# Attention scores computed twice, once with keys on the partitions; maxima over one PSUM bank at a time, exponentials over two banks

### What is the reference?

```python
def _L0_attn_ref(x, Wq, Wkv, Wout, bout, Wg, bg, lq1, lk1, lq2, lk2, ln_gamma, ln_beta):
    ...
    q = q.reshape(b, n, 2 * H, DH).transpose(0, 2, 1, 3) * scale
    k = k.reshape(b, n, 2 * H, DH).transpose(0, 2, 1, 3)
    v = v.reshape(b, n, H, 2 * DH).transpose(0, 2, 1, 3)
    dots = jnp.einsum('bhid,bhjd->bhij', q, k)
    attn = jax.nn.softmax(dots, axis=-1)
    lam = lam1 - lam2 + LAMBDA_INIT
    attn = attn.reshape(b, H, 2, n, n)
    attn = attn[:, :, 0] - lam * attn[:, :, 1]
    out = jnp.einsum('bhij,bhjd->bhid', attn, v)
    mu = jnp.mean(out, axis=-1, keepdims=True)
    var = jnp.var(out, axis=-1, keepdims=True)
    out = (out - mu) * jax.lax.rsqrt(var + LN_EPS) * ln_gamma + ln_beta
    out = out * (1.0 - LAMBDA_INIT)
    out = out.transpose(0, 2, 1, 3).reshape(b, n, H * 2 * DH)
    gates = x @ Wg + bg
    out = out * jax.nn.sigmoid(gates)
    return out @ Wout + bout
```

### What does the change do?

The maxima still come from scores with queries on the partitions, now over one bank per map, 14 units ahead of the exponentials. GpSimd splits the negated maxima of two heads (a group of six units) into three bf16 parts, TensorE transposes them, ScalarE copies them and a DMA writes them to three more rows (96 to 98) of the stacked queries. The stacked keys have ones there. A second pair of matmuls, with keys on the partitions, so gives scores minus maximum, and one exponential over both banks writes what the product with the values takes. The transposes of the exponentials and their copies are gone. The sum of the exponentials comes out of the product: the values are centred over the 32 columns of a head and their last column is set to one. The last column of the output is then rebuilt as the negated sum of the 31 others. The tile of the mean-free output is no longer computed on GpSimd.

```diff
+KR = 96 + 3
...
-    front["qe"], front["ke"] = (sb(n, [96, 16, L], BF16) for n in ("qe", "ke"))
+    front["qe"], front["ke"] = (sb(n, [KR, 16, L], BF16) for n in ("qe", "ke"))
...
+    ROWS, Q = 6, 4
+    AHEAD = 14
...
-        s_ps = [ps(f"s{k}", [128, 2, 512]) for k in range(2)]
-        t_ps = [ps(f"t{k}", [128, 512]) for k in range(2)]
+        s_ps = [ps(f"s{k}", [128, 512]) for k in range(2)]
+        st_ps = [ps(f"st{k}", [128, 2, 512]) for k in range(2)]
...
 @block.sync
+                def shift_rows(g):
+                    sp.wait_ge(s["nT"], g + 1)
+                    sp.dma_start(qe[g // GROUPS % 2][96:KR, Q * (g % GROUPS):Q * (g % GROUPS) + Q, :],
+                                 nT[g % 2][:, :]).then_inc(s["nx"], 16)
+                def loads(m):
+                    if m >= 2:
+                        sp.wait_ge(s["st"], U * (m - 1))
+                    for side in range(2):
+                        load_parts(sp, scratch, qe[m % 2], ke[m % 2], (s["q_dram"], s["k_dram"]), m - 1, s["qe"], side, range(6))
...
+                shift_rows(4)
+                loads(2)
+                for g in range(5, 9):
+                    shift_rows(g)
...
 @block.gpsimd
+                def split_shift(g):
+                    shift, part = nmx[g % 4][:, :, :, :].rearrange("p a b c -> p a (b c)"), np_[g % 2]
+                    nothing = zero[:, :].unsqueeze(2).broadcast_to([128, NT, Q])
+                    pl.wait_ge(s["mx"], 2 * ROWS * g + 2 * ROWS)
+                    if g >= 2:
+                        pl.wait_ge(s["nt_ps"], g - 1)
+                    pl.tensor_tensor(part[:, :, 0, :], shift, nothing, ALU.add).then_inc(s["nhi"], 1)
...
+                def heads(m, between):
+                    squares(pl, m)
+                    between(0)
+                    deviations(m)
+                    between(1)
+                    gated(pl, m)
+                    between(2)
...
 @block.tensor
-                def transposes(n, k, u):
...
+                def scores(t):
...
                     for m in range(2):
-                        mm = pe.matmul(s_ps[u % 2][:, m, 0:L], qe[k][:, 2 * hd + m, 128 * ic:128 * ic + 128], ke[k][:, 2 * hd + m, :],
+                        if t >= 1:
+                            pe.wait_ge(s["mx"], 2 * t + m - 1)
+                        pe.matmul(s_ps[m][:, 0:L], qe[n % 2][0:96, 2 * hd + m, 128 * ic:128 * ic + 128], ke[n % 2][0:96, 2 * hd + m, :],
+                                  start=True, stop=True).then_inc(s["s_ps"], 1)
+                def shifted_scores(t):
+                    n, g, j, a = unit_of_scores(t)
+                    hd = 2 * (g % GROUPS) + a
+                    if t % ROWS == 0:
+                        pe.wait_ge(s["nx"], 16 * g + 16)
+                    if t >= 2:
+                        pe.wait_ge(s["ex"], t - 1)
+                    for m in range(2):
+                        mm = pe.matmul(st_ps[t % 2][:, m, 0:L], ke[n % 2][:, 2 * hd + m, 128 * j:128 * j + 128], qe[n % 2][:, 2 * hd + m, :],
                                        start=True, stop=True)
+                    mm.then_inc(s["st"], 1)
+                def outputs(g, j):
+                    pe.wait_ge(s["ex"], 6 * g + 2 * j + 2)
...
+                    for q in range(Q):
+                        hd = 2 * (g % GROUPS) + q // 2
+                        mm = pe.matmul(av_ps[32 * q:32 * q + 32, 0:L], val[n % 2][:, j, DV * hd:DV * hd + DV], ET[g % 2][:, q, j, :],
+                                       start=(j == 0), stop=(j == NT - 1))
...
+                for t in range(AHEAD):
+                    scores(t)
+                    if t in PRIMING:
+                        run(PRIMING[t])
+                for t in range(LAST + 1):
+                    if t + AHEAD < END:
+                        scores(t + AHEAD)
+                    if t < END:
+                        shifted_scores(t)
+                    if t >= 3 and t % 2 and (t - 3) // ROWS < ALL_GROUPS:
+                        outputs((t - 3) // ROWS, (t - 3) % ROWS // 2)
+                    if t in TASKS:
+                        run(TASKS[t])
...
 @block.scalar
-                    for m in range(2):
-                        a = act.activation(E[u % 3][:, m, :], s_ps[u % 2][:, m, 0:L], ACT.Exp, bias=nmx[:, u % 4, m:m + 1],
-                                           accum_out=Z[k][:, u, m:m + 1])
+                    act.wait_ge(s["st"], t + 1)
+                    act.activation(ET[g % 2][:, 2 * a:2 * a + 2, j, :], st_ps[t % 2][:, :, 0:L], ACT.Exp).then_inc(s["ex"], 1)
...
 @block.vector
-                    v.wait_ge(s["s_ps"], U * n + u + 1)
-                    v.tensor_reduce(nmx[:, u % 4, :], s_ps[u % 2][:, :, 0:L], AX_X, ALU.max, negate=True).then_inc(s["mx"], 1)
+                    for m in range(2):
+                        v.wait_ge(s["s_ps"], 2 * t + m + 1)
+                        v.tensor_reduce(nmx[g % 4][:, ic, a, m:m + 1], s_ps[m][:, 0:L], AX_X, ALU.max, negate=True).then_inc(s["mx"], 1)
...
-                def second_map(n, u):
...
                     if part == 0:
-                        v.reciprocal(rz[:, :, :], Z[k][:, 4 * c:4 * c + 4, :]).then_inc(s["rz"], 1)
+                        v.reciprocal(rz[:, :, :], outs[:, :, :, DV - 1]).then_inc(s["rz"], 1)
```

More of the change, by code:

```diff
@@ L606, in body @@
                             attention_norm(c - 3)
+                        if c == 1 and last:
+                            centred_values()
                     v.wait_ge(s["s_ps"], CH * n + CH + 2)
@@ L671, in attention_stage @@
[L671 to L675, removed]
+        nmx = [sb(f"nmx{k}", [128, NT, 2, 2]) for k in range(4)]
+        np_ = [sb(f"np{k}", [128, NT, 3, Q], BF16) for k in range(2)]
+        nr = sb("nr", [128, NT, 4])
+        nT = [sb(f"nT{k}", [12, L], BF16) for k in range(2)]
@@ L707, in attention_stage @@
-        ROUTING = {7: ("rn", 0), 8: ("rn", 1), 11: ("rl", 0)}
-        r0 = mem["r0"]
[L710 to L719, removed]
@@ L744, in gated @@
             eng.wait_ge(s["og"], m + order + 1)
-            eng.tensor_tensor(o2[:, at, :], oc[:, at, :], per_group(bet[:, :], rows), ALU.add).then_inc(s["ob"], 1)
+            eng.tensor_tensor(o2[:, :, h0:h1], oc[:, :, h0:h1], per_group(bet, h0, h1), ALU.add).then_inc(s["ob"], 1)
             eng.wait_ge(s["ob"], m + order + 1)
             eng.wait_ge(s["sg"], m + 1)
-            eng.tensor_tensor(of[:, at, :], o2[:, at, :], sg[:, at, :], ALU.mult).then_inc(s["of"], 1)
-        def there(u, first, last):
-            return not (u < 0 and first) and not (u >= U and last)
+            eng.tensor_tensor(of[:, :, h0:h1], o2[:, :, h0:h1], sg[:, :, h0:h1], ALU.mult).then_inc(s["of"], 1)
@@ new lines, in _ @@
+                pl.memset(one[:, :], 1.0)
+                pl.memset(half[:, :, :], -0.5).then_inc(s["half"], 1)
+                pl.wait_ge(s["half"], 1)
+                pl.tensor_tensor(identb[:, :], W("ident"), zero[:, :].broadcast_to([128, 128]), ALU.add).then_inc(s["ident"], 1)
+                deviation(1)
+                split(1, 0)
+                split_shift(0)
+                for c in (1, 2, 3):
+                    split(1, c)
+                pl.wait_ge(s["gb"], 1)
+                split_shift(1)
@@ new lines, in _ @@
+                pl.wait_ge(s["nlo"], 2)
+                pl.memset(ke[1][96:KR, :, :], 1.0).then_inc(s["ones1"], 1)
+                pl.wait_ge(s["ones1"], 1)
+                deviation(2)
+                split_shift(2)
+                split(2, 0)
+                split(2, 1)
+                split_shift(3)
+                split(2, 2)
+                split(2, 3)
+                split_shift(4)
+                split_shift(5)
+                gate_plus_one(0)
+                deviation(3)
+                heads(0, lambda i: split_shift(6 + i))
@@ new lines, in _ @@
+                for c in range(4):
+                    split(3, c)
+                pl.memset(r0["norm"]["hn"][:, :, :, :, C - 1:C], 1.0)
+                pl.memset(r0["gate"]["wp"][:, :, :, :], 0.0).then_inc(s["r_zeros"], 1)
+                pl.wait_ge(s["r_zeros"], 1)
+                pl.memset(r0["gate"]["wp"][:, :, :, 24:25], 1.0).then_inc(s["r_ones"], 1)
+                pl.wait_ge(s["r_ones"], 1)
+                split_shift(9)
+                gate_plus_one(1)
+                heads(1, lambda i: split_shift(10 + i))
@@ L981, in output, with exps @@
-                def output(n, g):
-                    act.wait_ge(s["av_ps"], 2 * (G * n + g) + 6)
-                    act.wait_ge(s["ot_ps"], G * n + g + 1)
-                    act.copy(oT[g % 2][:, :], av_ps[:, 0:256]).then_inc(s["av"], 1)
-                def evac(name, c, m, k, ahead=True, guard=False):
+                def exps(t):
+                    n, g, j, a = unit_of_scores(t)
+                    if t % ROWS == 0 and g >= 2:
+                        act.wait_ge(s["avm"], NT * g - NT)
+                    act.wait_ge(s["st"], t + 1)
```

(98 more changed lines are left out.)

539 lines of the change are left out of this document (208 added, 331 removed), and 10 rows, old and new, of the table FRAMES.

### What does the profiler show before the change?

One profiled execution on the slowest core, in us unless ns is written; L12 is line 12 of the kernel. 1 busy time (PEld: TensorE's weight loads), 2 busy tenths in 40 slices (PEclk: granted clock), 3 DMA queues, 4 the chain that ended last, 5 costly groups with the idle time before them and its releaser, 6 DMA issues. The chain is left out here.

```text
span 565.3 us, 8466 instructions; the slowest of 8 cores (558.1 to 565.3 us)
## 1 busy us (share of the span) xinstructions
PE 447.3 (79%) x3064; PEld 250.4 (44%) x3064; DVE 334.3 (59%) x670; ACT 275.6 (49%) x708; POOL 133.1 (24%) x103
## 2 busy tenths in 40 slices
PE   1478989761899889989997987378978878689885
PEld 1134434320566556656575765224534433224223
DVE  1434774741787999889888997721545432642341
ACT  1313323320799889968987874044422314342430
POOL 0093070310130137415720282230010010000000
PEclk9978999995699999999999999559667556899997
DMA  8940000196059019602910000000000000000001
GB/s 231 332 141 0 1 2 0 33 151 67 1 120 133 2 44 141 72 1 80 158 17 2 1 3 1 0 2 0 2 0 0 1 0 0 1 1 1 0 0 29
DMA packets 22297, 25.04 MB, mean 44 GB/s; under 512 B 3184, under 2 KB 21616, under 8 KB 21744
## 3 DMA queue, kind: packets, MB, share of 16 engines
q1 hardware_dynamic: 22256, 24.50, 22.3%
HBM read 19.38 MB, written 5.11 MB: 43 GB/s over the span
## 5 line engine op out<-in xcount | busy, mean ns | idle before, releaser
L971 ACT ACTIVATE a_e<-a_s,a_nmx 128x384 f32<-128x384 f32 x192 | 111.5, 595 | 15.3 <-DVE a_nmx L1053 14.9
L1053 DVE TENSOR_REDUCE a_nmx<-a_s 128x2 f32<-128x768 f32 x96 | 91.2, 951 | 10.7 <-PE a_s L840 10.2
L850 PE MATMUL a_t<-w,a_e 128*128 128x128 f32 x576 | 86.5, 282 | 8.5 <-DVE a_dt L1081 7.0
L850 PEld LDWEIGHTS a_t<-w,a_e 128*128 128x128 f32 x576 | 68.1, 144 | 29.4 <-DVE a_dt L1081 11.6
L1719 DVE TENSOR_TENSOR k_gw<-k_gl,k_w 128x768 f32<-128x768 f32 x32 | 30.5, 954 | 48.7 <-PE k_a L1475 38.4
L1664 ACT ACTIVATE k_gl<-k_l 128x768 f32<-128x768 f32 x36 | 29.1, 811 | 50.5 <-PE k_l L1581 50.5
L1081 DVE COPY a_dt<-a_t 128x384 f32<-128x384 f32 x96 | 51.8, 540 | 0.5 <-PE a_t L850 0.3
L979 ACT COPY a_dt<-a_t 128x384 f32<-128x384 f32 x96 | 47.6, 496 | 7.4 <-PE a_t L850 7.3
L840 PE MATMUL a_s<-n_ke,n_qe 96*128 96x384 bf16 x96 | 25.5, 351 | 21.3 <-SPq L764 16.4
L971 ACT ACTIVATION_READ_ACCUMULATOR a_e<-a_s,a_nmx 128x1 f32 x192 | 41.7, 217 | 0.0
L1581 PE MATMUL k_l<-k_hTr,w 64*128 64x384 f32 x144 | 39.6, 610 | 1.6 <-ACT k_r1wTf L1619 1.6
(11 more groups left out here) (367 smaller groups left out, 784.8 us busy)
## 6 DMA issues: line engine op xcount, KB each, us to landing
n_scratch<-n_parts SPq DMA_DIRECT2D x16, 288.0 KB, 3.5
w<-pack_dram SPq DMA_DIRECT2D x1, 3920.0 KB, 32.2
n_qe<-n_scratch SPq DMA_DIRECT2D x12, 192.0 KB, 7.1
n_ke<-n_scratch SPq DMA_DIRECT2D x12, 192.0 KB, 9.2
a_qe<-n_scratch SPq DMA_DIRECT2D x12, 192.0 KB, 6.0
a_ke<-n_scratch SPq DMA_DIRECT2D x12, 192.0 KB, 7.6
x_r<-x_dram SPq DMA_DIRECT2D x1, 2048.0 KB, 12.3
t_x<-x_dram SPq DMA_DIRECT2D x1, 2048.0 KB, 22.1
```

What stands on the lines that cost most here:

```text
L850: mm = pe.transpose(t_ps[m][:, 128 * j:128 * j + 128], E[u % 3][:, m, 128 * j:128 * j + 128], W("ident"))
L971: a = act.activation(E[u % 3][:, m, :], s_ps[u % 2][:, m, 0:L], ACT.Exp, bias=nmx[:, u % 4, m:m + 1], accum_out=Z[k][:, u, m:m + 1])
L1053: v.tensor_reduce(nmx[:, u % 4, :], s_ps[u % 2][:, :, 0:L], AX_X, ALU.max, negate=True).then_inc(s["mx"], 1)
```

### What were the times without the change?

| | before |
|---|---|
| time, median of 3 runs | 571.19 us (567.08 to 571.21) |
| time of the profiled execution | 567.03 us |
| its span on the profiled core | 565.3 us |
| first start of a maximum in the attention | 140.2 us |
| last start of one | 341.2 us |
| PE, DVE, ACT busy, whole span | 447.3, 334.3, 275.6 us |
| PE, DVE, ACT busy from 147 to 345 us | 178.68, 173.42, 166.69 us |
| granted TensorE clock, 147 to 345 us | 0.98 |
| granted TensorE clock, 363 to 565 us | 0.76 |

### What happened to the run time?

The kernel now needs 5.7% more time.

The changed kernel takes 602.52 us (median of 4 runs, 598.91 to 604.19) against 570.42 us before (567.08 to 571.21). The ratio is 1.057 (95% interval 1.050 to 1.064), so it is slower by 32 us. The profiled execution took 604.19 us, with a span of 602.4 us.

What follows compares the result with a forecast made beforehand. No single engine was taken to set the pace; TensorE, VectorE and ScalarE together held a unit near 2.09 us. 14 units at 1.2, 82 at 1.65, 14 at 1.35: 171 us for 201, about 5 given back; 545 us, range 528 to 562.

Steps and rivals of the forecast that it cites:

- The work of each engine for a unit: In the attention loop, estimates per unit after the change: 1.5 us of TensorE, about 1.45 of VectorE, 1.25 of ScalarE.
- A unit at 1.65 us because of the handover: Attention loop: TensorE and VectorE hand two single banks to and fro, so 82 units take 1.65 us each, not 1.5.
- A filling of 14 units at 1.2 us, 17 us,: Start of the attention loop: maxima run 14 units ahead of the exponentials, at 1.2 us a unit.
- The last 14 units at 1.35 us, 19 us,: End of the attention loop: the last 14 units, without maxima, take 1.35 us each.
- 5 us for transfers and GpSimd: Attention loop: waits for the shifts' small transfer behind twelve large loads, and for GpSimd, give back about 5 us.
- GpSimd's part: Attention loop: waits for GpSimd between its long operations, within the about 5 us shared with the shifts' transfer.
- The end of the stage a little shorter, the rest unchanged: After the attention loop: the stage's end gets a little shorter; everything from 363 us on stays.
- The rival: Attention loop: bank handover eats the transposes' gain, units stay 2.0 us, filling adds: about 585 us; slower by over 1%: 0.07.

### Why was the prediction wrong?

The prediction was 545 us (528 to 562), faster with a chance of 0.88. The kernel took 602.5 us and is 32 us slower than before. Outright: the main cause is that the maxima run 14 units ahead of the exponentials. That leaves 24.0 us at the start in which nothing is exponentiated, where it was 1 us. It also asks for each image's queries and keys 12 units earlier, and TensorE waited 20.7 us for transfers. The faster unit, which was to pay for this, gave back only 9 us over the 96 units. With the maxima 2 units ahead and the exponentials not depending on them, nearly all other work kept, the kernel took 569.9 us, level with before. With only the large loads left out it took 578.4 us.

On the profiled core the forecast for the attention loop and the measurement compare as follows (us):

| part | forecast | measured |
|---|---|---|
| filling, 14 units of maxima alone | 17 | 24.0 |
| 82 units with both, without waits for transfers | 135 | 167.5 |
| last 14 units, exponentials alone | 19 | 24.8 |
| waits for transfers (forecast: with GpSimd's) | 5 | 20.7 |
| sum | 176 | 237.0 |

Besides, the first maximum started 5.8 us later, for which the forecast had no term; some 2 us of it are the next image's normalization ahead of it, the rest is within the variation between cores.

- **The work of each engine for a unit** was forecast at 1.5 us of TensorE, 1.45 of VectorE and 1.25 of ScalarE. In the kernel without loads, between 200 and 290 us, VectorE was busy 1.45 us a unit on the profiled core (65.17 us for 45 units) and ScalarE 1.10 (49.63): the forecast was right for VectorE and a little high for ScalarE. TensorE was busy 1.73 us a unit there (77.80) at a clock of 0.92. With four banks for the maxima it was 1.57 us (78.62 us for 50 units) at 0.98, so the estimate was near for a clock close to full.
- **A unit at 1.65 us because of the handover** is the step that failed by most. The 82 units measured 2.04 us without the waits, against 2.09 before, and gave back 4 us instead of 36. The step was to allow 0.15 us above TensorE's work for two engines that hand two single banks to and fro. Without the loads a unit took 1.95 us on average (median of the cores), and with four banks for the maxima besides 1.90 us. That kernel took 561.8 us, 17 us less than with two banks: 8 us in the filling and 5 us (by the median of the cores; 8 us on the slowest) from the first to the last exponential. So the handover was priced too low, but it is not all that was missing. Changing the order of TensorE's or VectorE's instructions instead moved the time by 0.3 to 2.2 us.
- **A filling of 14 units at 1.2 us, 17 us,** took 24.0 us, 1.71 us a unit. TensorE's clock stood at 0.50 throughout, and a pair of score matmuls that takes 0.49 us at full clock took up to 0.97 with its wait. With four banks for the maxima the filling took 15.8 us at a clock of 0.79. With maxima of 0.21 us in place of 0.55 it took 20.2 us on a core whose clock stayed at 0.50 and 15.5 to 16.6 us on the six cores where it was 0.85 to 1.00 for most of it. The forecast held for the high clock and left out the low one.
- **The last 14 units at 1.35 us, 19 us,** took 24.8 us, with the choice of experts standing beside GpSimd's operations. With that block moved back behind the loop they took 20.7 us.
- **5 us for transfers and GpSimd** was the right mechanism in part and a quarter of its size. The small transfer of the shifts did queue behind twelve large loads, 14.7 us from issue to use, of which TensorE waited 9.3 us. Not forecast was that the score matmuls, 14 units ahead, would also wait for the loads themselves, twice, 11.3 us.
- **GpSimd's part** was sought in its long operations and the shifts. What the runs showed is VectorE operations that stood still beside it, in the choice of experts above all: the kernel with that block moved back took 595.3 us, 7 us less.
- **The end of the stage a little shorter, the rest unchanged:** right, 3.7 us shorter, and 202 us both times.
- **The rival** was that the handover eats what the transposes gave back, a unit stays at 2.0 us, and the filling comes on top, for about 585 us. In its size that happened, and the waits for loads came on top of it; that the handover is the whole reason is not shown, as two more banks gave back only 5 to 8 us of the loop. The rival had been given 7 in 100. The profile before spoke for it: all three engines were busy 86 to 91%, so each found its next input nearly always ready, and an estimate from each engine's work alone leaves out whether that stays so.

What stays open: how the 2.0 us divide between banks, the tasks on the one shared bank and the clock. Two remedies were not tried: a shorter lookahead with the exponentials still using the shifts, and the shifts' transfer on a queue of its own or ahead of the loads.

### What carries over to other kernels?

Before halving the work of a loop in which every engine is some 90% busy, count the buffers between each pair of engines after the change. Without the loads, busy time per unit fell from 1.88 to 1.45 us on VectorE and from 1.81 to 1.10 us on ScalarE here, the unit only from 2.09 to 1.95 us, and two more banks between TensorE and VectorE were worth 17 us, about half of it in the filling. A two-pass scheme pays its lookahead twice, as filling at the start and as an earlier deadline for everything that the first pass reads; write down both, with the time from release of a buffer to the landing of its next load. Reordering one engine's list only moved a wait to its neighbour here. A rate read from 90 us of the slowest core can mislead: 45 against 50 units looked like a tenth, but the other cores had 47 or 48 against 49 or 50, and over the whole loop it was 3%.

### What did the runs show of the hardware?

VectorE operations stood still until a GpSimd instruction beside them ended. The changed kernel's timeline at the start of the loop:

```profile
170.78 5.21 POOL L870 MEMSET a_ke<- 3x6144 bf16 x1
...
171.22 4.80 DVE L1093 TENSOR_SCALAR n_nm<-n_sm 128x3 f32<-128x3 f32 x1
...
172.09 3.94 DVE L1086 TENSOR_REDUCE a_nmx<-a_s 128x1 f32<-128x384 f32 x2
```

A tensor_scalar over three columns (0.16 us elsewhere) lasted until a memset of three partitions ended, with two maxima queued behind it; TensorE waited 3.1 us for the bank. In the last image two-input operations took 1.5 to 1.9 us beside GpSimd's operations on 768 columns, while a reduction among them took 0.25 us.

The Trainium skill, "SBUF — State Buffer", section "Who interferes with whom", has the rule: VectorE and GpSimd share one pair of ports as an exclusive lock held for a whole instruction; a VectorE operation with two SBUF inputs contends with a GpSimd operation that reads SBUF, copies and tensor_scalar can contend in their two-port modes, and tensor_reduce does not. The durations above agree, but for the first two-input operation shown: it took 0.25 us although GpSimd's had started 0.01 us earlier.

The granted clock between 200 and 290 us was 1.00 before, with TensorE 91% busy, 0.90 after, with 76%, and 0.96 to 0.98 on the eight cores of the kernel with four banks, with 87 to 89%. It was 0.50 on all eight cores through the filling of the changed kernel, in which the score matmuls waited for the maxima one pair after the other. With shorter maxima, the same program had 0.85 to 1.00 on six cores and 0.50 to 0.52 on two from 146 to 160 us, and its filling took 15.5 to 16.6 us on the six and 19.3 and 20.2 us on the two.
